# Attention 1 in 16 units of half a batch, with part of its sums on GpSimd, and FFN 2 with one branch and paired outputs

## The diff under test

Attention 1 becomes a pipeline of 16 units, one for each batch and key tile. ScalarE copies the first scores to bf16 in SBUF, where VectorE takes the maxima over heads as a tree of pairs; the maximum is one bf16 value, so it is subtracted with one product instead of two. Exponentials of unit u and copies of unit u+1 alternate. GpSimd adds the heads in pairs (16 to 8), VectorE the rest of the tree, then the reciprocal and the product, in two halves. Values of unit u-2, projections and outputs are spread among the scores of unit u; probs is a ring of three units, and packed queries and keys a ring of two. In FFN 2, TensorE takes the branch once for all after the first hidden product, with the remaining three chunks written out on one side and as a loop on the other; the first two outputs of each hidden and last product run in turns over the parts, and hidden outputs use four banks.

The core of the diff:

```diff
+KEYS_APART = (0, 1, 2)
 PACK_RING, CTX_RING = 3, 4
+PROB_RING, UNITS1, AHEAD1 = 3, B * ST, 3
...
+        S1 = sb("S1", [P, H, S], BF16, s1_ctx)
...
+        M8 = sb("M8", [P, HPH, S], BF16, m8_ctx)
...
+        probs = [sb(f"probs{i}", [P, H, S], F32, att) for i in range(PROB_RING)]
+        hpart = sb("hpart", [P, HPH, S], F32, att)
+        hsum = sb("hsum", [P, S], F32, att)
+        m1 = [sb(f"m1_{i}", [P, S], BF16, att) for i in range(2)]
         nident_bf = sb("nident_bf", [P, P], BF16, att)
...
+        HID2 = (ps[4], ps[5], ps[0], ps[1])
+        LAST2 = (ps[6], ps[7], ps[4], ps[5])
...
+        def copied1(u, k):
+            return k + 1 if u == 0 else HPH + H * (u - 1) + max(k, 2 * k - AHEAD1 + 1) + 1
+        def exped1(u, k):
+            return HPH + H * u + (min(2 * k + AHEAD1, HPH + k) if u + 1 < UNITS1 else k) + 1
...
+                def pair_sums1(u, half):
+                    pool.wait_ge(s["sc1_done"], exped1(u, 4 * half + 3))
+                    wait(pool, s["sum1_step"], 4 * u)
+                    h = HPH * half
+                    pool.tensor_tensor(hpart[:, 4 * half:4 * half + 4], probs[u % PROB_RING][:, h:h + 4], probs[u % PROB_RING][:, h + 4:h + 8],
+                                       ALU.add).then_inc(s["hpart_ready"], 1)
...
+                if L == 1:
+                    for u in range(UNITS1):
+                        if u:
+                            pair_sums1(u - 1, 1)
+                        if u % ST == 0 and exists(u // ST + 1):
+                            pack_batch(u // ST + 1)
+                        pair_sums1(u, 0)
+                    pair_sums1(UNITS1 - 1, 1)
...
-                def for_maxima(b, par, v, t, e):
-
-                    k = 8 * t + e
+                def for_maxima(u, k):
+                    b, t = divmod(u, ST)
+                    n_ = copied1(u, k)
+                    if t == 0 and k == 0:
+                        pe.wait_ge(pack[b % 2], packed(i, b % 2, b // 2 + 1))
+                        pe.wait_ge(pack_k[b % 2], keys_packed(i, b % 2, b // 2 + 1))
+                    wait(pe, s["sc1_done"], n_ - 4)
+                    for f in range(2):
+                        mm = pe.matmul(A[(n_ - 1) % 4][:, f], Kpack[b % 2][0:ROWS, 2 * k + f, t * P:(t + 1) * P],
+                                       Qpack[b % 2][0:ROWS, 2 * k + f], start=True, stop=True)
+                    mm.then_inc(s["sc1_ps"], 1)
+                def less_maxima(u, k):
+                    b, t = divmod(u, ST)
+                    n_ = exped1(u, k)
                     if k == 0:
...
+                        pe.wait_ge(s["m1_ready"], u + 1)
+                    pe.wait_ge(s["sc1_done"], n_ - 4)
                     for f in range(2):
...
+                        pe.matmul(A[(n_ - 1) % 4][:, f], Kpack[b % 2][0:ROWS, 2 * k + f, t * P:(t + 1) * P],
+                                  Qpack[b % 2][0:ROWS, 2 * k + f], start=True, stop=False)
+                        mm = pe.matmul(A[(n_ - 1) % 4][:, f], nident_bf[:], m1[u % 2][:], start=False, stop=True)
+                    mm.then_inc(s["sc1_ps"], 1)
+                def values1(u, c):
+                    b, t = divmod(u, ST)
+                    if c % 2 == 0:
+                        pe.wait_ge(s["norm1"], 2 * u + c // 2 + 1)
+                    if t == 0 and c == 0:
+                        pe.wait_ge(s["v_copied"], 8 * i + b + 1)
                         wait(pe, s["on_ready"], 8 * i + b)
-                    weighted(b, par, h, probs[:, :, h], s["av1_done"])
+                    for h in range(GROUP * c, GROUP * (c + 1)):
+                        r0 = VW * (h % GROUP)
+                        mm = pe.matmul(O[c // 2][r0:r0 + VW, c % 2], V[b % 2][:, t, h], probs[u % PROB_RING][:, h],
+                                       start=t == 0 and c % 2 == 0, stop=t == ST - 1 and c % 2 == 1)
+                    mm.then_inc(s["av1_done"], 1)
...
+                def unit1(u):
+                    b, even = u // ST, u % ST == 0
+                    nearer, later, back = u + 1 < UNITS1, even and exists(b + 2), (u - 5) // ST
+                    if nearer:
+                        for k in range(AHEAD1):
+                            for_maxima(u + 1, k)
+                    if even and b:
+                        proj_v(b, b % CTX_RING)
+                    for k in range(HPH):
+                        less_maxima(u, k)
+                        if nearer and k + AHEAD1 < HPH:
+                            for_maxima(u + 1, k + AHEAD1)
+                        if k % 2 == 0 and u >= 2:
+                            values1(u - 2, k // 2)
+                        if later and k in (1, 3):
+                            for c in range(KC):
+                                key_product(b + 2, (b + 2) % CTX_RING, (b + 2) // CTX_RING, k // 2, c)
+                        if later and k in (5, 6):
+                            for c in range(KC):
+                                query_product(b + 2, k - 5, c)
+                        if not even and back >= 0 and k < CH:
+                            for half in range(2):
+                                output_product(back, k // 2, 2 * (k % 2) + half)
...
                 def hidden(ch, stage, x16):
                     w, part = ((h1_2, partA), (h2_2, partB))[stage]
-                    for o in range(HT):
-                        wait(pe, s["f2_act"], (2 * ch + stage) * HT + o - 1)
-                        bank = ps[4 + o % 2][:].rearrange("p a b -> p (a b)")
+                    gelus = (2 * ch + stage) * HT
+                    def product(o, c):
+                        bank = HID2[o % 4][:].rearrange("p a b -> p (a b)")
+                        for v in range(2):
+                            mm = pe.matmul(bank, as_read(w[:, c, o * P:(o + 1) * P], x16), as_read(part[:, v, c], x16),
+                                           start=v + c == 0, stop=v == 1 and c == HT - 1)
+                        if c == HT - 1:
+                            mm.then_inc(s["f2_mm"], 1)
+                    wait(pe, s["f2_act"], gelus - 2)
+                    if stage == 0:
+                        wait(pe, s["f2_y"], ch * TPC)
+                    for c in range(HT):
+                        parts_ready(ch, stage, c)
+                        for o in range(2):
+                            product(o, c)
+                    if stage == 0:
+                        pe.wait_ge(s["f2_hA"], ch * HT + HT)
+                    for o in range(2, HT):
+                        wait(pe, s["f2_act"], gelus + o - 3)
                         for c in range(HT):
...
+                            product(o, c)
                 def last(ch, x16):
-                    for t in range(TPC):
-                        wait(pe, s["f2_y"], ch * TPC + t - 1)
+                    def product(t, c):
                         cols = slice(t * P, (t + 1) * P)
+                        for v in range(2):
+                            mm = pe.matmul(LAST2[t][:, 0], as_read(partA[:, v, c, cols], x16), as_read(w3_2[:, c], x16),
+                                           start=v + c == 0, stop=v == 1 and c == HT - 1)
+                        if c == HT - 1:
+                            mm.then_inc(s["f2_yps"], 1)
+                    wait(pe, s["f2_y"], ch * TPC)
+                    for c in range(HT):
+                        parts_ready(ch, 2, c)
+                        for t in range(2):
+                            product(t, c)
...
-                def rest(ch):
-                    either(wide(1), lambda x16: hidden(ch, 1, x16))
-                    either(wide(1), lambda x16: last(ch, x16))
+                def chunk(ch, x16):
+                    for o in range(HT):
+                        up(ch, o, x16)
+                    hidden(ch, 0, x16)
+                    hidden(ch, 1, x16)
+                    last(ch, x16)
+                def rest(x16):
+                    hidden(0, 1, x16)
+                    last(0, x16)
+                    if x16:
+                        for ch in range(1, NCH):
+                            chunk(ch, x16)
+                    else:
+                        with pe.Fori(1, NCH) as ch:
+                            chunk(ch, x16)
...
+                either(wide(1), rest)
...
+                def exp1(u, k):
+                    n_ = exped1(u, k)
+                    act.wait_ge(s["sc1_ps"], n_)
+                    if k == 0:
+                        wait(act, s["av1_done"], CH * (u - PROB_RING + 1))
+                    act.activation(probs[u % PROB_RING][:, 2 * k:2 * k + 2], A[(n_ - 1) % 4][:], ACT.Exp).then_inc(s["sc1_done"], 1)
+                def copy1(u, k):
+                    n_ = copied1(u, k)
+                    act.wait_ge(s["sc1_ps"], n_)
+                    if k == 0 and u:
+                        act.wait_ge(s["m1_step"], 4 * (u - 1) + 2)
+                    act.activation(S1[:, 2 * k:2 * k + 2], A[(n_ - 1) % 4][:], ACT.Copy).then_inc(s["sc1_done"], 1)
...
+                def unit1(u):
```

(211 more changed lines are left out.)

158 lines of the change are left out of this document (26 added, 132 removed).

## What the kernel has to compute

```python
# attention 1 (Qh, Kh, Vh: batch, head, position, 16; scale 1 / 4)
energy = jnp.einsum('bhqd,bhkd->bhqk', Qh, Kh) * scale
attn = jax.nn.softmax(energy, axis=1)
out = jnp.einsum('bhqk,bhkd->bhqd', attn, Vh)
out = out.transpose(0, 2, 1, 3).reshape(b, -1, D_MODEL)
return out @ Wo_w.T + Wo_b

# FFN 2 (_tlin(x, w, s) = einsum('bsi,oi->bso', x, w) * s; 256 -> 1024 -> 1024 -> 1024 -> 256)
h = jax.nn.silu(_tlin(x, w1_w, w1_s)) * _tlin(x, w2_w, w2_s)
h = jax.nn.gelu(_tlin(h, h1_w, h1_s), approximate=False)
h = jax.nn.gelu(_tlin(h, h2_w, h2_s), approximate=False)
return _tlin(h, w3_w, w3_s)
```

## The kernel as it stood

| | us |
|---|---|
| median of 3 runs (2217.88 to 2219.03) | 2218.71 |
| profiled execution, its own time | 2221.51 |
| profiled execution, its span | 2219.5 |
| TensorE busy (mean granted clock 0.871) | 1703.4 |
| VectorE busy | 1209.5 |
| ScalarE busy | 801.9 |
| GpSimd busy | 242.0 |

### One profiled run, no edit

The page is one execution under the profiler, slowest core; times in us unless marked ns, Lnnn a source line. Parts: engine busy times, 40 slices in busy tenths (PEclk is TensorE's granted clock), DMA queues, the critical chain, the costliest instruction groups (busy, mean ns, idle before and its releaser), DMA issues.

```text
span 2219.5 us, 30671 instructions
## 1 busy us (share of the span) xinstructions
PE 1703.4 (77%) x10791; PEld 1278.8 (58%) x10792; DVE 1209.5 (54%) x2181; ACT 801.9 (36%) x1752; POOL 242.0 (11%) x234
## 2 busy tenths in 40 slices
PE   5999843966667775358887999899867775599998
PEld 3777642844344553135554677777744444599997
DVE  5555347128998999765664443434466663522221
ACT  2555411215333342225554622212177762122221
POOL 1111002421000000021110000000010000233332
PEclk8999955988778887568998999999989985799999
DMA  7554060244223220655541300000165426422221
GB/s 142 68 68 59 1 251 15 43 90 71 34 41 51 37 29 1 213 102 69 68 59 67 146 2 2 2 2 2 36 93 74 65 29 214 182 41 38 34 36 29
DMA packets 91948, 144.65 MB, mean 65 GB/s; under 512 B 13802, under 2 KB 80882, under 8 KB 88434
## 3 DMA queue, kind: packets, MB, share of 16 engines
q1 hardware_dynamic: 76450, 115.44, 24.0%
q0 software_dynamic: 15360, 27.28, 7.7%
HBM read 75.63 MB, written 27.79 MB: 47 GB/s over the span
## 4 chain that ended last, share of the span: by engine, by line
PE 59%; DVE 23%; issue 7%; ACT 5%; DMA 3%; SPq 2%; DVEq 0%; POOL 0%; ACTq 0%; POOLq 0%
PE ps L1211 11%; PE ps L1286 6%; PE ps L861 6%; PE ps L1297 6%; PE ps L1196 3%; PE ps L915 3%; DVE mx L1817 3%; DVE hpart L1898 3%; PE ps L852 3%; DVE hsum L1903 3%; PE ps L1131 2%; PE ps L1121 2%; PE ps L824 2%; ACT pT L1417 2%; PE ps L774 1%
## 5 line engine op out<-in xcount | busy, mean ns | idle before, releaser
L1817 DVE TENSOR_REDUCE mx<-ps 128x2 f32<-128x512 f32 x256 | 169.8, 687 | 148.8 <-PE ps L827 76.9
L1412 ACT ACTIVATE pT<-ps 128x512 f32<-128x512 f32 x256 | 146.0, 595 | 165.8 <-PE ps L855 91.4
L852 PE MATMUL ps<-Qpack,Kpack 99*128 99x256 bf16 (+1 forms) x768 | 165.9, 289 | 34.7 <-ACT pT L1417 16.6
L824 PE MATMUL ps<-Kpack,Qpack 97*128 97x256 bf16 x512 | 119.0, 293 | 47.5 <-DVE mx L1817 27.5
L861 PE MATMUL ps<-pT,V 128*32 128x256 f32 x1536 | 116.8, 421 | 48.5 <-DVE V L1836 42.0
L1286 PEld LDWEIGHTS ps<-xgT,XNT 128*128 128x128 f32 x1280 | 150.5, 193 | 1.9
L1286 PE MATMUL ps<-xgT,XNT 128*128 128x128 f32 x1280 | 150.6, 276 | 0.0
L1297 PE MATMUL ps<-w,mid 128*128 x640 | 144.6, 379 | 0.0
L1417 ACT ACTIVATE pT<-ps,nmax 128x256 f32<-128x256 f32 x256 | 118.0, 496 | 56.4 <-DVE nmax L1827 55.5
L861 PE MATMUL ps<-probs,V 128*32 128x256 f32 x512 | 68.2, 533 | 83.3 <-DVE probs L1907 83.3
L1211 PE MATMUL ps<-partB,h 128*128 128x512 f32 x512 | 124.9, 406 | 8.9 <-DVE partB L2193 7.6
(11 more groups left out here) (302 smaller groups left out, 3417.6 us busy)
## 6 DMA issues: line engine op xcount, KB each, us to landing
Qpack<-QP SPq DMA_DIRECT2D x192, 128.0 KB, 6.9
w<-in_w SPq DMA_DIRECT2D x16, 1024.0 KB, 6.9
Kpack<-KP POOLq DMA_DIRECT2D x96, 128.0 KB, 4.6
Kpack<-KP SPq DMA_DIRECT2D x96, 128.0 KB, 4.3
ctxT<-in_ctxT SPq DMA_DIRECT2D x32, 256.0 KB, 6.8
h<-h_rows SPq DMA_DIRECT2D x2, 4096.0 KB, 22.5
wd<-in_wd SPq DMA_DIRECT2D x4, 1536.0 KB, 14.8
xn_rows<-xn SPq DMA_DIRECT2D x16, 256.0 KB, 2.9
```

What stands on the lines that cost most here:

```text
L824: mm = pe.matmul(A[2 + h % 2][:, t], Qpack[j][0:MASK_ROW + 1, h, t * P:(t + 1) * P], Kpack[j][0:MASK_ROW + 1, h], start=True, stop=L != 0)
L852: mm = pe.matmul(A[h % ring][:, t], Kpack[par][0:rows, h, t * P:(t + 1) * P], Qpack[par][0:rows, h], start=True, stop=L != 0)
L1412: act.activation(pT[h % 8][:], A[h % 2][:], ACT.Exp).then_inc(s["exp_done"], 1)
L1817: dve.tensor_reduce(mx[:, :, h], A[2 + h % 2][:], AX.X, ALU.max).then_inc(s["smax_done"], 1)
```

## Expected

The prediction took VectorE to bound attention 1 and TensorE's work plus idle time at branches to fill FFN 2's chunks. It summed 2218.7 - 71 (attention 1) - 22 (FFN 2) to about 2125 us, 2085 to 2155 in 8 of 10.

## On the chip

Change in run time: -5.4%.

The kernel after takes 2099.51 us (median of 4 runs, 2096.02 to 2104.25) against 2218.87 us before: a ratio of 0.9464, with a 95% interval from 0.944 to 0.9488. The profiled execution has a span of 2094.4 us, against 2219.5.

The account below looks back on a forecast made before the run.

Parts of the forecast that it names:

- VectorE sets the pace of attention 1: Attention 1 before the change: VectorE was taken as the limit, 43.48 of a batch's 47.90 us, TensorE 33.66, ScalarE 17.09.
- GpSimd and VectorE exclude each other: Attention 1, GpSimd's pair sums: VectorE is held up while GpSimd adds, so up to 4.4 us a unit come back.
- A unit of 17.5 us: Attention 1, half a batch: VectorE work near 15.8 us, or 13.4 with bf16 maxima, plus GpSimd's hold-up, taken as 17.5.
- the sum around the units: Attention 1: some 16.5 units (289 us) from near 533 us, then 12 us of tail, ending near 834 instead of 905.
- FFN 2: FFN 2 chunks: one branch and paired outputs return 6 us in most of four chunks, about 22 us in all.
- pairing and branches: FFN 2: one branch and paired outputs were together credited with the idle 4.21 and 2.27 us a chunk.
- The way to the slower side: Attention 1: exclusion and in-order queues make engines alternate, 26 us or more a unit, kernel near 2266 us; slower had chance 0.03.

## Afterwards

### Why the prediction was right, and where its terms were off

The forecast was 2125 us with a range from 2085 to 2155; measured were 2099.5 us, inside the range and 26 us below its middle. The gain was 119 us against a forecast 94.

- **VectorE sets the pace of attention 1, before and after: right.** It was busy in 43.48 of a batch's 47.90 us before and in 34.77 of 35.34 us after (there with the time that GpSimd held it up). With the pair sums moved from GpSimd to VectorE, it was busy in 31.11 of 31.62 us, and the kernel took 2071.0 us.
- **The main cause of the gain** is attention 1, 91.9 us of it: VectorE has less to do a batch (its busy time fell from 43.48 to 34.77 us) and hardly waits any more (its idle time fell from 4.4 to 0.6 us). Three kernels divide this. With the new units but the old strided reductions, all on VectorE, the kernel took 2120.7 us and a batch 37.6 us in place of 47.9: units, order and bf16 maxima are worth about 10 us a batch. The tree of additions in place of the reductions, still all on VectorE, takes off another 50 us (2071.0 us, 31.6 us a batch). Moving the tree's first level to GpSimd gives 28.5 us back (2099.5 us, 35.3 us a batch).
- **GpSimd and VectorE exclude each other: right, and well sized.** The forecast read it from two copies that took 8.67 us beside a GpSimd addition, and charged up to 4.4 us a unit. Measured: 8.3 us a batch, so 4.15 a unit. The Trainium skill, SBUF — State Buffer, section "Who interferes with whom", says that a VectorE instruction with two SBUF inputs contends with a GpSimd instruction that reads SBUF. The same page of the Trainium skill, section "SBUF: two separate sides", says that whichever of the two starts first gets the shared ports for the whole instruction. The trace agrees in both directions: maxima of 0.69 us took 2.65 to 2.82 us, and a GpSimd addition that began during a product was recorded as 4.07 us and not 2.35.
- **A unit of 17.5 us: right, and in its parts.** Measured: 35.34 / 2 = 17.67 us, of which 13.2 are VectorE's own work (13.4 forecast with bf16 maxima), 4.15 the time held up by GpSimd and 0.3 idle time.
- **The step that failed is the sum around the units**, 16.5 units from 533 us on and a tail of 12 us, which ended attention 1 at 834 us; it ended at 808.9, 25 us earlier. The first exponentials began at 525.0 us and not at 533, since the maxima of one tile are enough to start (3.8 us of these 8 came before the stage). From there to the end of the last normalisation were 277.8 us, not 289: that is 15.7 units of 17.67 us and not 16.5, as units near the ends are shorter (the last two took 30.8 us from reciprocal to reciprocal, where two in the middle take 35.3). Then the tail was 6.1 us, not 12.
- **FFN 2: right in kind, too small.** The forecast took 6 us a chunk from idle time at the branches of 4.21 and 2.27 us, about 22 us in all. Undoing FFN 2's part alone cost 29.8 us, and by the trace the stage lost 27.8. One looped chunk went from 95.40 to 84.70 us. Of these 10.7 us, 6.9 were idle time of TensorE, near the forecast's 6, and 3.8 were products that became shorter (TensorE's busy time fell from 87.27 to 83.46 us), a term that the forecast put at nothing: the clock behind the idle time was slow. The windows around the 2.2 us of idle ahead of the second hidden product, in the kernel before (stretch, its length, then busy time of each engine with TensorE's products first; the last three figures are granted clock, DMA share, GB/s):

```profile
1461.50:1463.70 2.20, 0.00 (x0) 0.00 (x0) 1.35 (x3) 0.69 (x1) 0.00 (x0) 1.00 0.00 0
1463.70:1466.00 2.30, 2.24 (x5) 1.77 (x6) 1.83 (x4) 0.00 (x0) 0.00 (x0) 0.53 0.03 7
1466.00:1470.00 4.00, 4.00 (x16) 3.22 (x15) 0.00 (x0) 0.59 (x1) 0.00 (x0) 0.84 0.00 0
1470.00:1495.00 25.00, 25.00 (x110) 20.18 (x108) 7.84 (x14) 4.23 (x7) 0.00 (x0) 1.00 0.01 1
```

  After 2.2 idle microseconds the granted clock is 0.53 for 2.3 us and 0.84 for 4 more, that is, partly the lower of its two levels, 1.2 GHz; so the product that follows took 31.57 us, and in the kernel after the second hidden products of the same three chunks take 29.90 to 30.02 us. In the chunk of the kernel after, the mean clock is 1.00. Not every such gap had this price: with the old FFN 2 behind the new attention 1, a gap of 2.24 us was followed by a clock of 0.50 over 2.3 us, and one of 2.54 us by 1.00.
- **The forecast put pairing and branches into one term.** With the outputs unpaired and the single branch kept, FFN 2 took 2.9 us more, so most of the 28 us belongs to the single branch and the written-out chunks. By the timeline of the kernel before, the idle time at the branches and at the loop's return adds up to 17.2 us, and the products right behind it were some 8 us longer than in the kernel after. The single branch, the written-out chunks and the four banks were not tried one by one.
- **The way to the slower side** (engines in alternation, 26 us a unit) did not come about: VectorE had about 0.3 us of idle time a unit.

### What to carry to other kernels

Before work is moved from VectorE to GpSimd, compare what VectorE saves with how long GpSimd's instruction holds it up: here each addition of 1.22 us that was saved cost VectorE about 2.1 us, and the kernel is 28.5 us faster without the move. Less work on the engine that sets the pace and an order that hides its waits pay together: adding the heads as a tree, alone and in the old order, gave 27.8 us, and in the new units 50. An idle gap of TensorE costs its own length and can bring a stretch of slow clock behind it.

### What the runs showed of the hardware

- Maxima of 1024 bf16 elements with all operands in SBUF took 0.63 to 0.69 us on VectorE, and additions of 1024 float32 elements 1.22 us. The Trainium skill, VectorE: DVE Perf Modes, section "What auto-detection actually checks", says that a faster mode is taken if every tensor is 16-bit with a unit step; the trace agrees, with 0.69 against 1.22 us.
- The same branch of TensorE's queue can cost much or nothing. In the looped chunks of the kernel before, TensorE was idle for 2.27 to 2.81 us ahead of the second hidden product, at most 0.54 us ahead of the last and not at all ahead of the first; with the same FFN 2 code behind the new attention 1 it was 2.24 to 2.54 us ahead of the first and 0.45 to 0.65 ahead of the second. Each return to the start of the loop cost 4.21 or 4.22 us before and 4.46 or 4.75 there, while the first entry into the loop, through the same branch, left no gap. What decides this is not shown. The trace of the kernel before named a VectorE instruction as the releaser ahead of the second hidden product, and it was not the cause.
- The profiled times of a stage that no edit touches (attention 2) ranged from 236.75 to 243.59 us, with the granted clock from 0.89 down to 0.85. Differences of that size in a whole kernel's time are not to be read as the work of an edit without a look at the stages.
